# One core: output gate moved to other column groups, longer filler matmuls around table loads, feed-forward norms on VectorE

### What does this kernel compute?

```python
# attention block, after the heads: y = o @ w_out.T + b_out
x1 = _layernorm(y + x, ln1_g, ln1_b)
ff = jax.nn.gelu(y @ w1.T, approximate=False) * (y @ wv.T)
ff = ff @ w2.T
t  = t + _layernorm(ff + x1, ln2_g, ln2_b)
# recurrent cell over the 256 tokens, 4 batches at a time, on _ln_t(t)
def step(carry, xs):
    h, c = carry
    xi_t, xf_t, xg_t, xo_t = xs
    i_t = jax.nn.sigmoid(xi_t + h @ V_i)
    g_t = jnp.tanh(xg_t + h @ V_c)
    o_t = jax.nn.sigmoid(xo_t + h @ V_o)
    c_new = h * c + i_t * g_t
    h_new = o_t * jnp.tanh(c_new)
    return ((h_new, c_new), h_new)
```

### What does the change do?

Four things are changed.

- The output gate (gate 2) had its sums on partitions 64 to 127 of the bank of the cell tile. Now it has them on partitions 0 to 63 of the bank that also holds the cell state (`b_cs`), in the columns of even or odd tiles. Its preload waits for the last output tanh of the tile before.
- In the steps behind a table load (`switched`) the plan is reduced by 900 ns, and the limit of 1536 filler columns is lifted. By the constants these are 2944 columns where there were 896 (`o`=20) and 2560 where there were 384 (`o`=-2, that is step 30 of a tile). In the steps `o`=26 to 30 of tile 0, ahead of the cell, 1536 columns stand where 512 stood.
- The gain and bias of the two feed-forward norms leave GpSimd. VectorE does each norm in two instructions, (x - mean) * gain and then * 1/sigma + bias, where it did one and GpSimd two.
- The product of the feed-forward halves and the matmul behind it move from `o`=24 to 25, the statistics of the second norm from the place beside the tanh of the cell (25) to the place beside the gates (26), and the copy of the cell's input from beside the tanh of step 30 to beside the gates of step 31.

```diff
-NARROW = 24
-NARROWED = 25
-STATS = (22, 25, 28)
+NARROW = 25
+NARROWED = 26
+STATS = (22, 26, 28)
 AGGR = (23, 26, 28)
-NORM = (24, 27, 29)
+CENTRED = (24, 27)
+SCALED = (24, 28, 29)
+NS_TABLE = 900
 MOST = 3 * 512
...
         def gate_out(m, gate, rows, cols):
-            half, place = ((0, 0), (0, P), (C, 0))[gate]
-            return b_cell[m % 2][half + rows.start:half + rows.stop, place + cols.start:place + cols.stop]
+            place = (0, P, P * (m % 2))[gate]
+            return (b_cell[m % 2] if gate < 2 else b_cs)[rows, place + cols.start:place + cols.stop]
...
-                    if o == NORM[0]:
-                        pool.wait_ge(x1_norm, m + 1)
-                        nc.gpsimd.tensor_tensor(X1[:], X1[:], VEC[:, VEC_G1, :], ALU.mult).then_inc(x1_gain, 1)
-                        pool.wait_ge(x1_gain, m + 1)
-                        nc.gpsimd.tensor_tensor(X1[:], X1[:], VEC[:, VEC_B1, :], ALU.add).then_inc(x1_done, 1)
...
                 for gate in range(3):
+                    if gate == 2 and m >= 1:
+                        pe.wait_ge(o_gate, STEPS * m)
                     nc.tensor.matmul(gate_out(m, gate, slice(0, C), slice(0, P)), UW[:, gate, :],
...
+            def switched(g):
+                return any(o in (EXP_TABLE + 1, GELU_TABLE + 1) for _, o in at(g))
...
-                return ns + NS_STATES * (leaving(g) is not None)
+                return ns + NS_STATES * (leaving(g) is not None) - NS_TABLE * switched(g)
...
-                    if g < LAST - 1:
-                        fill(min(MOST, P * ((NS_STEP - planned(g)) // NS_FILL)), b_cell[(m + 1) % 2])
+                    gate_sums(m, s, 0)
+                    gate_sums(m, s, 1).then_inc(ig_mm, 1)
+                    idle = b_cell[(m + 1) % 2]
+                    cols = P * ((NS_STEP - planned(g)) // NS_FILL)
+                    if not switched(g):
+                        cols = min(cols, MOST)
+                    if g == LAST - 1:
+                        cols = 0
+                    gate_sums(m, s, 2).then_inc(o_mm, 1)
+                    fill(cols, idle)
                 elif start(0) + WEIGH_AT[0] < g < start(0) + CELL_READY:
-                    fill(COLS_EARLY, b_cell[1])
+                    fill(COLS_EARLY if g < start(0) + NARROWED else MOST, b_cell[1])
...
+            def centre(m, j, r, gain):
+                dve.wait_ge(t_mv, 3 * m + j + 1)
+                nc.vector.scalar_tensor_tensor(out=r, in0=r, scalar=mv[:, j, 0:1], in1=VEC[:, gain, :],
+                                               op0=ALU.subtract, op1=ALU.mult).then_inc(centred, 1)
+            def scale(m, j, dst, r, bias):
+                dve.wait_ge(centred, 2 * m + j + 1)
+                dve.wait_ge(t_rs, 3 * m + j + 1)
+                return nc.vector.scalar_tensor_tensor(out=dst, in0=r, scalar=rs[:, j, :], in1=bias,
+                                                      op0=ALU.mult, op1=ALU.add)
...
-                    if o == NORM[0]:
-                        norm_apply(m, 0, X1[:], R1[:]).then_inc(x1_norm, 1)
+                    if o == CENTRED[0]:
+                        centre(m, 0, R1[:], VEC_G1)
+                    if o == SCALED[0]:
+                        scale(m, 0, X1[:], R1[:], VEC[:, VEC_B1, :]).then_inc(x1_done, 1)
...
+                    if o == CELL_READY:
+                        dve.wait_ge(xt_mm, m + 1)
+                        nc.vector.tensor_copy(XT[0:C, m, :, :].rearrange("p t b -> p (t b)"), b_t[0:C, 0:P]
+                                              ).then_inc(xt_done, 1)
...
-                    if o == CELL_INPUT:
-                        dve.wait_ge(xt_mm, m + 1)
-                        nc.vector.tensor_copy(XT[0:C, m, :, :].rearrange("p t b -> p (t b)"), b_t[0:C, 0:P]
-                                              ).then_inc(xt_done, 1)
```

More of the change, by code:

```diff
@@ L222, in hybrid_kernel @@
                              "t_rs", "t1_done", "ln3_done", "xt_mm", "xt_done"))
-        x1_norm, x1_gain, x1_done, r2_norm, r2_gain = (sem(n) for n in (
-            "x1_norm", "x1_gain", "x1_done", "r2_norm", "r2_gain"))
+        centred, x1_done = sem("centred"), sem("x1_done")
         st_done = sem("st_done")
@@ L624, in beside, with gate_sums @@
                     turn_states(leaving(g))
+            def gate_sums(m, s, gate):
+                for r in (slice(0, HC), slice(HC, C)):
+                    mm = nc.tensor.matmul(gate_out(m, gate, r, slice(B * s, B * (s + 1))), VW[:, gate, r],
+                                          H[:, (STEPS * m + s - 1) % RING, :], start=False, stop=True,
+                                          skip_group_check=True)
+                return mm
             for g in EVERY:
@@ L971, in beside_gates @@
                         nc.vector.tensor_tensor(R2[:], b_t[:, 0:C], X1[:], ALU.add).then_inc(r_done, 1)
[L972 to L975, removed]
+                    if o == STATS[1]:
+                        dve.wait_ge(r_done, 2 * m + 2)
+                        norm_stats(m, 1, R2[:])
+                    if o == CENTRED[1]:
+                        centre(m, 1, R2[:], VEC_G2)
+                    if o == SCALED[1]:
+                        scale(m, 1, T1[:, m, :], R2[:], TB[:, m, :]).then_inc(t1_done, 1)
                     if o == STATS[2]:
@@ L996, in beside_tanh @@
                         norm_stats(m, 0, R1[:])
-                    if o == STATS[1]:
-                        dve.wait_ge(r_done, 2 * m + 2)
-                        norm_stats(m, 1, R2[:])
+                    if o == AGGR[1]:
+                        norm_aggr(m, 1)
                     if o == AGGR[2]:
                         norm_aggr(m, 2)
-                    if o == NORM[2]:
+                    if o == SCALED[2]:
                         norm_apply(m, 2, LN3[:], T1[:, m, :]).then_inc(ln3_done, 1)
-                    if o == CELL_INPUT:
-                        dve.wait_ge(xt_mm, m + 1)
-                        nc.vector.tensor_copy(XT[0:C, m, :, :].rearrange("p t b -> p (t b)"), b_t[0:C, 0:P]
-                                              ).then_inc(xt_done, 1)
             for g in EVERY:
```

### What did one profiled run look like?

One profiled execution on the slowest core, in us unless ns is written; L12 is line 12 of the kernel. 1 busy time (PEld: TensorE's weight loads), 2 busy tenths in 40 slices (PEclk: granted clock), 3 DMA queues, 4 the chain that ended last, 5 costly groups with the idle time before them and its releaser, 6 DMA issues.

```text
span 444.6 us, 14683 instructions
## 1 busy us (share of the span) xinstructions
PE 405.4 (91%) x5607; PEld 217.2 (49%) x5607; DVE 242.6 (55%) x1144; ACT 270.1 (61%) x1142; POOL 68.2 (15%) x164
## 2 busy tenths in 40 slices
PE   7999989886998899889989998999899889988896
PEld 2655544553554455445545554555455535543332
DVE  2577743443656455656555654565446546664443
ACT  1766644662774677478657856685667567753443
POOL 6000004012212011301031111121112111120000
PEclk9999998996999689989998998699869989999999
DMA  7000000000000000000000000000000000000000
GB/s 231 0 1 3 0 1 0 1 1 0 4 4 2 5 1 4 1 5 3 3 1 4 4 1 2 4 4 3 1 6 1 4 2 4 4 2 5 1 1 5
DMA packets 2243, 3.76 MB, mean 8 GB/s; under 512 B 1277, under 2 KB 1726, under 8 KB 2174
## 3 DMA queue, kind: packets, MB, share of 16 engines
q1 hardware_dynamic: 1872, 2.32, 1.7%
q10 hardware_dynamic: 302, 0.52, 0.4%
HBM read 2.57 MB, written 0.26 MB: 6 GB/s over the span
## 4 chain that ended last, share of the span: by engine, by line
PE 64%; ACT 16%; DVE 13%; issue 5%; POOL 1%; DMA 1%; DVEq 0%
PE bank L361 15%; PE bank L633 15%; PE bank L490 8%; DVE bank L1022 5%; ACT SA L757 5%; PE bank L428 5%; PE bank L416 5%; PE bank L501 4%; DVE H L1032 4%; ACT L746 4%; ACT bank L764 4%; PE bank L518 3%; PE bank L389 2%; ACT E L734 1%; PE bank L555 1%
## 5 line engine op out<-in xcount | busy, mean ns | idle before, releaser
L361 PE MATMUL bank<-FB 128*128 128x512 bf16 (+2 forms) x615 | 178.4, 382 | 1.2 <-DVE FB L790 1.2
L633 PEld LDWEIGHTS bank<-H,VW 128*32 128x32 f32 x3072 | 55.2, 113 | 111.3 <-DVE H L1032 106.9
L633 PE MATMUL bank<-H,VW 128*32 128x4 f32 x3072 | 77.7, 182 | 24.6 <-DVE H L1032 14.3
L757 ACT ACTIVATE SA<-bank 64x8 f32<-64x8 f32 x256 | 44.5, 174 | 89.3 <-PE bank L633 87.8
L1022 DVE TENSOR_TENSOR_SCAN bank<-SA 64x12 f32<-64x12 f32 x256 | 49.5, 193 | 80.9 <-ACT SA L757 79.4
L1032 DVE SCALAR_TENSOR_TENSOR H<-TO,bank 64x4 f32<-64x4 f32 x256 | 40.9, 160 | 42.9 <-ACT bank L764 39.6
L361 PEld LDWEIGHTS bank<-FB 128*128 128x128 bf16 x615 | 45.8, 100 | 25.4 <-issue 6.8
L335 POOL TENSOR_SCALAR E<-E,rinv 128x256 f32<-128x256 f32 x56 | 26.8, 478 | 160.1 <-DVE rinv L913 160.1
L490 PE MATMUL bank<-KF,QB 128*128 128x256 f32 x128 | 48.4, 464 | 1.6 <-DVE rinv L913 1.2
L764 ACT ACTIVATE bank<-bank 64x4 f32<-64x4 f32 x256 | 38.4, 150 | 17.9 <-DVE bank L1022 1.9
L761 ACT ACTIVATE TO<-bank 64x4 f32<-64x4 f32 x256 | 43.6, 170 | 6.2
(11 more groups left out here) (120 smaller groups left out, 354.8 us busy)
## 6 DMA issues: line engine op xcount, KB each, us to landing
AW<-in_attn_w SPq DMA_DIRECT2D x1, 768.5 KB, 8.2
DW<-in_dcn_w SPq DMA_DIRECT2D x1, 576.0 KB, 6.8
X<-in_x_fm SPq DMA_DIRECT2D x1, 256.0 KB, 3.3
X<-in_x_fm ACTq DMA_DIRECT2D x1, 256.0 KB, 5.5
out_dram<-OUT SPq DMA_DIRECT2D x8, 32.0 KB, 1.5
CW<-in_conv_w SPq DMA_DIRECT2D x1, 243.5 KB, 4.3
VEC<-in_vecs SPq DMA_DIRECT2D x1, 160.0 KB, 8.1
K<-in_consts ACTq DMA_DIRECT2D x1, 154.0 KB, 3.5
```

Of the source, the lines that this page charges most:

```text
L361: nc.tensor.matmul(idle[:, 0:n], FB[:, 0:P], FB[:, 0:n], start=True, stop=True)
L633: mm = nc.tensor.matmul(gate_out(m, gate, r, slice(B * s, B * (s + 1))), VW[:, gate, r], H[:, (g - 1) % RING, :], start=False, stop=True, ...
L757: nc.scalar.activation(SA[:, 0, :, 1:3].rearrange("p b g -> p g b"), b_cell[m % 2][0:C, 0:2 * P].rearrange("p (g s b) -> p g s b", g=2, b= ...
```

### What were the times without the change?

| | before |
|---|---|
| time, median of 3 runs | 446.27 us (445.75 to 447.76) |
| the profiled execution: own time, span | 446.74 us, 444.6 us |
| mean granted TensorE clock | 0.942 |
| TensorE busy | 405.4 us, 91% |
| of that filler (L361), 615 matmuls | 178.4 us |
| VectorE / ScalarE / GpSimd busy | 242.6 / 270.1 / 68.2 us |
| scan (L1022), 256 | 49.5 us, mean 193 ns |
| tanh of the output gate (L761), 256 | 43.6 us, mean 170 ns |

### What happened to the run time?

The kernel now needs 3.5% less time.

The kernel after the change takes 431.72 us (median of 4 runs, 430.58 to 432.01), the kernel before beside it 447.01 us (445.75 to 448.33). The ratio is 0.9653, with a 95% interval of 0.9616 to 0.9689: 15.3 us faster. The forecast was 427 us, with a range of 420 to 438 us. Medians and spreads in this document are over all executions of a kernel, while a ratio leaves out those that took over 1.5% longer than the kernel's fastest.

The account below looks back on a forecast made before the run. The cell's loop (matmuls, tanh, scan, tanh, state product) was taken to bound the kernel where the change acts. Terms: 446.3 - 16 - 2 - 4 + 1 = 425 us, raised to 427 as some drop may survive; range 420 to 438 us.

Parts of the forecast that it names:

- The drops behind the Exp loads cost 16 us, and vanish.: Cell's loop behind Exp loads: about 41 us at the lower clock, steps 1.92 instead of 1.17 us; filler saves 16 us.
- About 3 us at the hand-over to the cell and ahead of it.: Lower clock at the hand-over to the cell worth about 2 us; moved work saves 1 us ahead of the cell.
- the clock's loss outside the Exp loads: Of some 51 us at the lower clock, about 41 lie behind Exp loads; the rest at the hand-over to the cell.
- The moved product, statistics and copy take 3 us out of the cell's loop.: With norms on VectorE, short delays leave some steps of each tile: 0.4 us for a tile, 3 us in all.
- The queries behind the longer filler cost 1 us.: Queries now stand behind the long filler and may delay their tile by 0.2 us, 1 us in all.
- The output gate costs nothing, unless its tanh and the scan disturb each other in their common bank.: No term for the gate's move; only a bank conflict was feared; slower by over 0.5% had chance 0.05.
- The feared disturbance: Output tanh reads the bank the scan uses: at 0.1 us a step, 256 steps lose 26 us, kernel 453 us.
- The 2 us that the forecast added for a surviving drop: Allowance on the whole kernel's sum, in case some lower-clock stretch survives: 427 us predicted instead of 425.

### Why was the prediction right, and where it fell short?

The main cause of the 15.3 us is TensorE's clock. In the kernel before, TensorE was idle for 1.12 us in the step of each Exp table load in the cell's loop, the granted clock fell from 2.4 to 1.2 GHz soon after in all six tiles, and steps took up to 1.92 us instead of 1.19. The filler that now stands in that step is enough to keep the clock up: with this filler alone added to the kernel before, the time fell from 446.61 to 432.19 us and no drop was left behind the Exp loads. It is not the only thing in the change that does it: with the whole change and that filler taken away, the kernel took 435.79 us, with a drop behind one of the six Exp loads in the profiled execution. With the output gate put back as well, so that only the norms, the moved pieces and the filler ahead of the cell were left, it took 434.46 us (429.10 to 438.05) beside 443.04 us for the kernel before, with a drop behind four of the six.

Point by point:

- *The drops behind the Exp loads cost 16 us, and vanish.* Right. Steps 0 to 5 behind them became 15.3 us shorter together, and the mean clock went from 0.942 to 1.0. The forecast gave the credit to the filler as a whole; with it behind the Exp loads only the kernel took 430.44 us, so the half behind the Gelu loads (0.75 us idle before, and never followed by a drop) was not needed.
- *About 3 us at the hand-over to the cell and ahead of it.* Right in size: 2.6 us. From the Gelu load of tile 0 to the first state product the time fell by 1.2 us: 0.65 us by the shorter norm chain on VectorE (from the start of the residual add to that of the last norm: 4.29 us before, 3.64 after) and 0.7 us because the transpose, queries and preload behind it run at full clock, less 0.1 us elsewhere. Steps 1 to 4 of tile 0 gave 1.4 us more. The filler ahead of the cell leaves TensorE idle for 0.80 us before that transpose, where it was 3.40 us. In the five traces of kernels that have it no drop follows there, in the three without it one does; the norms moved together with it, so the two are not separated. The forecast put all of the clock's loss outside the Exp loads at this place. Of the 10.2 us, 3.4 us were a drop in the convolution, at 66.8 us; the kernel with filler behind the Exp loads only has such a drop too, and its tile 0 reaches the Gelu load no later (95.3 us, against 95.0 to 96.6 us in the traces without one).
- *The moved product, statistics and copy take 3 us out of the cell's loop.* Right in size: 2.6 us in steps 24, 25 and 27, 1.3 us in step 30, less 0.6 us in step 26, where the residual add and the statistics now both stand ahead of the scan: 3.3 us.
- *The queries behind the longer filler cost 1 us.* Right: with the gate on its old partitions step 31 takes 1.38 us in the first six tiles with this filler, and without it 1.36 us in the first and 1.19 us in the other five, 1.0 us in all. The filler behind the Gelu loads adds 0.3 us in step 21.
- *The output gate costs nothing, unless its tanh and the scan disturb each other in their common bank.* This is the step that failed. The forecast had no term for TensorE itself. With the output gate on the column groups of the other two (the partitions on which their sums land) the block of 12 gate matmuls takes 0.36 us instead of 0.29, and in the steps in which TensorE has no room left that goes straight into the step: 1.25 us instead of 1.19 in seven steps of each of seven tiles, 3.1 us in all, and 0.8 us more in steps 21 and 31. With the gate put back the cell's loop took 314.7 us instead of 318.8. The kernel took 427.33 us (426.56 to 428.17), the kernel after 431.72 (430.58 to 432.01). By the ratios to the kernel before, 0.958 and 0.965, their intervals (0.953 to 0.964, 0.962 to 0.969) just overlap; the trace separates them step by step. The feared disturbance did not come, but these traces hardly put it to the test: the output tanh now starts 0.07 us behind the tanh of the other gates where it was 0.20 us, and is over 0.03 us after the scan starts. The scan takes 192 ns where it took 193.

The forecast's terms added up to 425 us, over 6 us below the measured time. By the traces 4.0 us of that are the longer gate block, which had no term; 0.7 us are the smaller gain behind the Exp loads; and 0.9 us were lost ahead of the Gelu load of tile 0, where the kernels are the same and that load's start varies from 95.0 to 96.6 us between traces. The 2 us that the forecast added for a surviving drop were not needed for one, since none survived, and happened to cover such items. That the kernel with the gate put back took 427.33 us, so near to the forecast 427, is therefore in part luck.

The longer gate block may have a second effect. Among kernels without the filler behind table loads, the profiled executions had six drops behind Exp loads with nothing changed, one with only the gate moved, four with all but the gate moved and that filler, and one with all but that filler. A gate block that is 0.07 us longer leaves TensorE that much less idle in every step with room, and fewer Exp loads are followed by a drop. This is inferred from counts of single executions, and the mean clocks of all executions don't bear it out: 0.869 to 0.947 with only the gate moved and 0.942 to 0.961 with nothing changed; 0.969 to 0.987 with all but the filler and 0.959 to 0.982 with all but the filler and the gate. Moved alone the gate made the kernel slower: its four executions took 452.62 to 482.45 us, against 443.04 us for the kernel before.

Left open: whether the 0.07 us come from the column groups or from the bank, which were moved together (the gate on its old partitions, but in the bank of the cell state, was not tried, because there it would share partitions and bank with the cell state); and which of the other parts of the change, besides the filler behind the Exp loads, keeps the clock up behind most of them.

### What carries over to other kernels?

When a loop is bound by a chain over several engines, look for the places where TensorE's long idle stretches stand, and compare the granted clock behind each. Here filling the one kind of place that drops followed brought 14.4 us by itself, nearly as much as the whole change, and filling the places that no drop followed only added work. Filler was free only in steps with room: check for each step whether TensorE or the chain ends last before anything is added to TensorE, and count a move of small matmuls to other partitions as such an addition. The three kernels that had drops behind only some of their Exp loads spread widely (433 to 441 us, 429 to 438 us and 453 to 482 us, where the kernel after stayed within 1.5 us), so judge such variants by several executions and not by one trace.

### What did the runs show of the hardware?

- Twelve gate matmuls with their sums on partitions 0 to 63 take 0.36 us and their weight loads 0.27 us; with four of them on partitions 64 to 127 it is 0.29 and 0.21 us. The Trainium skill (TensorEngine Tiling (Array Packing), Key Properties) says that different tiles of the array can execute weight loads and matmuls in parallel. These numbers agree with that, though here the bank changed as well.
- The clock can stay low while TensorE is nearly full: in the kernel with only the gate moved it was at 0.50 for 41 us, with TensorE busy 9.2 to 9.5 us of 10 in the two windows shown. In the kernel before, drops behind Exp loads lasted 3.4 to 10.2 us and ended by step 6 of the tile. The Trainium skill (TensorE: Matmul & The Clock Gate, What's actually happening) describes a gate set by how busy TensorE has been recently. The drops behind idle time agree with it, this long stretch does not, by the busy time that the profile shows; its cause stays open.
- An idle stretch is not followed by a drop each time, and its length alone doesn't decide it: in the step of an Exp load 1.12 us was followed by a drop in six of six tiles (nothing changed), 1.05 us in one of six (only the gate moved), 0.99 us in four of six (all but the filler and the gate) and 0.93 us in one of six (all but the filler). Each is one profiled execution.
- The output tanh starts 0.20 us behind the tanh of the other gates when its gate lies on partitions 64 to 127 of the cell tile's bank, and 0.07 us behind when it lies on partitions 0 to 63 of the bank of the cell state, in all four traces of either kind; ScalarE's busy time is 270.1 us before and 242.7 us after. Partitions and bank were not separated here either.
